# Cross-attention with a quantised feed-forward: the scales of x for tiles 8 to 15 on GpSimd, its rounding on ScalarE, and the bias in two parts

**Profiler page.** One profiled execution on the slowest core, in us unless ns is written; L12 is line 12 of the kernel. 1 busy time (PEld: TensorE's weight loads), 2 busy tenths in 40 slices (PEclk: granted clock), 3 DMA queues, 4 the chain that ended last, 5 costly groups with the idle time before them and its releaser, 6 DMA issues.

```text
span 144.6 us, 3126 instructions
## 1 busy us (share of the span) xinstructions
PE 131.7 (91%) x942; PEld 106.2 (73%) x942; DVE 123.4 (85%) x277; ACT 119.1 (82%) x392; POOL 107.6 (74%) x154
## 2 busy tenths in 40 slices
PE   4998999999999999999998998965779999999682
PEld 4986969889999999999998876522445565555571
DVE  0159689897897999997999959799999999999972
ACT  3039997999999999989998997697769999997640
POOL 7038224678979999999985989398678988987530
PEclk9999999999999999999999999999999999999999
DMA  4999999800000000000000000020334664566523
GB/s 125 284 342 394 389 367 371 301 6 7 0 0 2 0 7 0 0 0 5 0 2 0 5 0 0 0 65 8 73 75 113 152 154 128 128 164 146 151 78 103
DMA packets 22065, 14.98 MB, mean 104 GB/s; under 512 B 14305, under 2 KB 20642, under 8 KB 22050
## 3 DMA queue, kind: packets, MB, share of 16 engines
q1 hardware_dynamic: 21842, 14.68, 34.1%
q10 hardware_dynamic: 208, 0.12, 0.4%
HBM read 9.29 MB, written 2.10 MB: 79 GB/s over the span
## 4 chain that ended last, share of the span: by engine, by line
PE 25%; DVE 16%; ACT 6%; issue 3%; POOL 1%; DVEq 0%; POOLq 0%
PE twin L1187 13%; PE twin L1221 7%; ACT expd L502 4%; DVE h_amax L919 3%; DVE h_sb L915 2%; PE twin L1168 1%; DVE stats L724 1%; PE twin L1087 1%; DVE twin L683 1%; DVE pt_lo L703 1%; DVE h_sb L907 1%; DVE w_q L742 1%; DVE h_unit_down L844 1%; POOL h_rounded L390 1%; PE twin L1158 1%
## 5 line engine op out<-in xcount | busy, mean ns | idle before, releaser
L502 ACT ACTIVATE expd<-twin,exp_bias,rstd 128x77 f32<-128x77 f32 x128 | 51.5, 455 | 1.4 <-DVE exp_bias L693 1.3
L1187 PE MATMUL twin<-w_q,xq_t 128*128 128x512 bf16 x112 | 27.9, 379 | 4.5 <-DVE h_sb L915 2.9
L502 ACT ACTIVATION_READ_ACCUMULATOR expd<-twin,exp_bias,rstd 128x1 f32 x128 | 31.3, 245 | 0.0
L390 POOL TENSOR_SCALAR h_rounded<-h_sb,h_mul 128x1024 f32<-128x1024 f32 (+1 forms) x16 | 17.6, 1103 | 7.7 <-DVE h_mul L932 6.9
L333 POOL TENSOR_TENSOR probs<-expd,inv_sum 128x512 f32<-128x512 f32 x16 | 16.8, 1052 | 8.3 <-DVE inv_sum L698 8.2
L1087 PE MATMUL twin<-bw_hi,pt_hi 128*128 128x256 f32 x80 | 20.4, 290 | 0.4 <-DVE x_sb L718 0.4
L1187 PEld LDWEIGHTS twin<-w_q,xq_t 128*128 128x128 bf16 x112 | 9.4, 97 | 15.0 <-issue 5.2
L1087 PE MATMUL twin<-bw_lo,pt_hi 128*128 128x256 f32 x80 | 19.8, 283 | 0.0
L919 DVE TENSOR_REDUCE h_amax<-h_sb 128x1 f32<-128x1024 f32 x16 | 19.4, 1215 | 0.0
L578 ACT ACTIVATE g_sq<-g_relu 128x1024 f32<-128x1024 f32 x14 | 14.8, 1059 | 4.8 <-DVE h_sb L915 4.7
L915 DVE TENSOR_TENSOR h_sb<-twin,g_sq 128x1024 f32<-128x1024 f32 x14 | 17.0, 1217 | 0.0
(11 more groups left out here) (125 smaller groups left out, 307.4 us busy)
## 6 DMA issues: line engine op xcount, KB each, us to landing
xt_sb<-x_t SPq DMA_DIRECT2D x4, 512.0 KB, 10.3
x_sb<-x SPq DMA_DIRECT2D x8, 256.0 KB, 8.8
out<-x_sb SPq DMA_DIRECT2D x16, 128.0 KB, 2.1
w_sb<-wg_t SPq DMA_DIRECT2D x1, 1024.0 KB, 10.4
w_sb<-wu_t SPq DMA_DIRECT2D x1, 1024.0 KB, 14.1
w_sb<-wd_t SPq DMA_DIRECT2D x1, 1024.0 KB, 15.4
wq_sb<-wq_t SPq DMA_DIRECT2D x1, 512.0 KB, 5.5
wo_sb<-wo SPq DMA_DIRECT2D x1, 512.0 KB
```

The source lines that it names most:

```text
L390: pool.tensor_scalar(h_rounded[:, u, 0:n], h_sb[:, u, 0:n], h_mul[:, u:u + 1], MAGIC, ALU.mult, ALU.add).then_inc(hr_done, 1)
L502: last = act.activation(expd[:, u, h * CTX:(h + 1) * CTX], ps[:, col:col + CTX], ACT.Exp, bias=exp_bias[:, u, h:h + 1], scale=rstd[:, bass ...
L1187: last = pe.matmul(ff_place(t, kind)[:, f * HF:(f + 1) * HF], xq_t[:, u, k, :], w_q[:, 2 * kind + k, f * HF:(f + 1) * HF], start=(k == 0), ...
```

**Old kernel.**

| what | before |
|---|---|
| time, median of 3 (range) | 146.82 us (146.29 to 148.64) |
| the profiled execution: its time, its span | 147.08 us, 144.6 us |
| busy over the span | PE 131.7, DVE 123.4, ACT 119.1, POOL 107.6 us |
| granted TensorE clock | 1.00 |
| window 95 to 100 us, busy of 5.00 | PE 4.01, DVE 4.97, ACT 5.00, POOL 4.36 |
| window 100 to 105 us | PE 2.87, DVE 4.93, ACT 3.12, POOL 3.45 |
| window 105 to 110 us | PE 4.31, DVE 5.00, ACT 3.97, POOL 4.09 |
| window 115 to 120 us | PE 5.00, DVE 5.00, ACT 4.67, POOL 4.61 |
| VectorE's later scales from 99.46 us on, busy, in order | 0.83, 0.21, 0.18, 0.11, 0.17, 0.21, 0.20, 1.04, 0.15 us |
| VectorE's two later epsilons | 1.01 us at 86.86, 0.39 us at 95.12 |
| VectorE's largest magnitudes of h for tiles 1 to 5 start at | 95.42, 98.33, 101.79, 105.61, 108.42 us |
| the bias product of a batch | 0.61 us (two instructions on the row of 1x256 f32) |

**Reference program.**

```python
x = x + (softmax(layernorm(x) @ Wq @ (ctx @ Wk).T * SCALE) @ (ctx @ Wv)) @ Wo + bo   # per head, 8 heads of 64
z = layernorm(x)
# act_quant(x): s = 127 / max(|x| of the row, 1e-5);  round(x * s) / s
# weight_quant(w): s = 1 / max(mean |w|, 1e-5);       clip(round(w * s), -1, 1) / s
g = act_quant(z) @ weight_quant(w_gate).T
u = act_quant(z) @ weight_quant(w_up).T
h = square(relu(g)) * u
x = x + act_quant(h) @ weight_quant(w_down).T
```

**Change tried.** For tiles 8 to 15, in two groups (8 to 13 and 14 to 15), GpSimd computes the epsilon, the step of x, its third power, the multiplier and the two units of h; VectorE keeps two reciprocals for each group, and three operations on single columns in attention step 12. ScalarE rounds x for all tiles from 5 on, one in each of the feed-forward's steps 0 to 10, and copies the transposed x ahead of relu in steps 0 and 1. At the end VectorE's `finish` of tile 11 and the inverse of tile 14's step stand ahead of the last `gated` product. The bias is split by GpSimd into two parts in the type float32r, and two products of that type add it instead of one in float32.

```diff
-        def rounded_by_act(t):
-            return t > XG and t % 2 == 1
+        MIDDLE, TAIL_PAIR = slice(PER_BATCH, LAST - 1), slice(LAST - 1, TILES)
+
+        def later_group(tiles):
+
+            return 1 if tiles is MIDDLE else 2
...
                                    stats2[:, both, 1:2].to_broadcast([P, 2, D]),
                                    ALU.subtract).then_inc(xc_done, 1)
-            def invert_std2(first, end):
-
-                tiles = slice(first, end)
-                pool.wait_ge(ve2_done, 1 if first == 0 else 2 if first == PER_BATCH else 3)
+            def invert_std2(tiles):
                 pool.tensor_tensor(rstd2[:, tiles], var_eps2[:, tiles], minus_half[:, tiles],
                                    ALU.pow).then_inc(rstd2_done, 1)
+
+            def later_std2(tiles):
+                pool.wait_ge(stats2_done, tiles.stop // 2)
+                pool.tensor_scalar(var_eps2[:, tiles], stats2[:, tiles, 2], 1.0 / D, LN_EPS, ALU.mult,
+                                   ALU.add).then_inc(ve2_done, 1)
+                pool.wait_ge(ve2_done, later_group(tiles) + 1)
+                invert_std2(tiles)
+
+            def x_steps(tiles):
+
+                link = 4 * later_group(tiles) - 4
+                pool.wait_ge(xamax_done, tiles.stop // 2)
+                pool.wait_ge(rstd2_done, later_group(tiles) + 1)
+                pool.tensor_tensor(x_step[:, tiles], x_amax[:, tiles], rstd2[:, tiles], ALU.mult).then_inc(xlink, 1)
+                pool.wait_ge(xlink, link + 1)
+                pool.tensor_scalar(x_step[:, tiles], x_step[:, tiles], Q_EPS, 1.0 / QMAX, ALU.max,
+                                   ALU.mult).then_inc(xlink, 1)
+
+            def x_cubes(tiles):
+                link = 4 * later_group(tiles) - 4
+                pool.wait_ge(xlink, link + 2)
+                pool.tensor_tensor(x_cube[:, tiles], x_step[:, tiles], x_step[:, tiles], ALU.mult).then_inc(xlink, 1)
+                pool.wait_ge(xlink, link + 3)
+                pool.tensor_tensor(x_cube[:, tiles], x_cube[:, tiles], x_step[:, tiles], ALU.mult).then_inc(xlink, 1)
+
+            def x_muls(tiles):
+                pool.wait_ge(xinv_done, 2 * later_group(tiles) - 1)
+                pool.tensor_tensor(x_mul[:, tiles], x_inv[:, tiles], rstd2[:, tiles], ALU.mult).then_inc(xmul_done, 1)
+
+            def later_h_units(tiles):
+                pool.wait_ge(w_consts, 6)
+                pool.wait_ge(xinv_done, 2 * later_group(tiles))
+                pool.tensor_scalar(h_unit_down[:, tiles], x_cube[:, tiles], w_gain_down[:, 0:1], 1.0, ALU.mult,
+                                   ALU.mult).then_inc(hunit_done, 1)
+                pool.tensor_scalar(h_least[:, tiles], x_cube_inv[:, tiles], w_least[:, 0:1], 1.0, ALU.mult,
+                                   ALU.mult).then_inc(least_done, 1)
             def round_w(n):
...
             def step_h(t, u):
                 pool.wait_ge(hamax_done, t + 1)
-                if t % PER_BATCH == 0:
-                    pool.wait_ge(least_done, t // PER_BATCH + 1)
+                if t in (0, MIDDLE.start, TAIL_PAIR.start):
+                    pool.wait_ge(least_done, (0, MIDDLE.start, TAIL_PAIR.start).index(t) + 1)
                 if t >= 2:
                     pool.wait_ge(yunit_done, t - 1)
...
+            pool.wait_ge(o_in, 32)
+            pool.tensor_copy(bo_parts[:, 0, :], bo_sb[:, :]).then_inc(bo_split, 1)
+            pool.wait_ge(bo_split, 1)
+            pool.tensor_tensor(bo_parts[:, 1, :], bo_sb[:, :], bo_parts[:, 0, :].bitcast(F32),
+                               ALU.subtract).then_inc(bo_split, 1)
...
                 if t == 4 or t == 8:
                     invert_std(t // 4 + 1)
                 if t == 9:
-                    invert_std2(0, PER_BATCH)
+                    pool.wait_ge(ve2_done, 1)
+                    invert_std2(slice(0, PER_BATCH))
                 if t == TILES - 2:
                     pool.wait_ge(least_done, 1)
                     round_x(2, 0)
                 if t == 12:
                     narrow_w(4)
                 if t == TILES:
-                    invert_std2(PER_BATCH, LAST - 1)
+                    later_std2(MIDDLE)
                     round_x(4, 0)
+                    x_steps(MIDDLE)
+                    x_cubes(MIDDLE)
                     step_h(0, 0)
                     round_h(0, 0)
                     narrow_h(0, 0, 0)
             step_h(1, 1)
-            invert_std2(LAST - 1, TILES)
+            later_std2(TAIL_PAIR)
             round_h(1, 1)
             narrow_h(1, 1, 0)
+            x_muls(MIDDLE)
             step_h(2, 0)
-            round_x(6, 0)
+            x_steps(TAIL_PAIR)
             for t in range(2, TILES):
                 round_h(t, t % 2)
                 if 2 < t + 1 < LAST:
                     step_h(t + 1, (t + 1) % 2)
                 if t < FIRST_LATE:
                     narrow_h(t, t % 2, t // 2)
+                if t == 2:
+                    x_cubes(TAIL_PAIR)
                 if t == 3:
-                    pool.wait_ge(xcoef, 13)
-                    round_x(8, 0)
-                if t in (5, 7, 9):
-                    round_x(t + 5, 0)
+                    later_h_units(MIDDLE)
+                if t == 4:
+                    x_muls(TAIL_PAIR)
+                if t == 5:
+                    later_h_units(TAIL_PAIR)
         @block.scalar
         def _(act):
                 act.wait_ge(xqt_done, t - 1)
                 act.wait_ge(xc_done, t // 2 + 1)
-                act.wait_ge(xcoef, 8 * (t // PER_BATCH) + 5)
+                if t < PER_BATCH:
+                    act.wait_ge(xcoef, 5)
+                else:
+                    act.wait_ge(xmul_done, 1 if t < MIDDLE.stop else 2)
                 act.activation(x_rounded[:, u, :], xc_sb[:, t, :], ACT.Copy, bias=MAGIC,
-                               scale=x_mul[:, t:t + 1]).then_inc(xr_odd_done, 1)
+                               scale=x_mul[:, t:t + 1]).then_inc(xr_act_done, 1)
             def copy_ht(t):
                 act.wait_ge(ht_done, t - FIRST_LATE + 1)
                                bias=-F16_ZERO).then_inc(xqt_copied, 1)
             def unit_y(t, u):
+                if t in (MIDDLE.start, TAIL_PAIR.start):
+                    act.wait_ge(hunit_done, (MIDDLE.start, TAIL_PAIR.start).index(t) + 1)
                 act.wait_ge(hstep_done, t + 1)
                 act.activation(y_unit[:, t:t + 1], h_step[:, u:u + 1], ACT.Copy,
                                scale=h_unit_down[:, t:t + 1]).then_inc(yunit_done, 1)
             def ff_step(t, u):
+                if t < HALVED:
+                    copy_xqt(t + 3, 1 - u)
                 if inside(t + 2):
                     gate_relu(t + 2)
-                if inside(t + 3):
+                if t >= HALVED and inside(t + 3):
                     copy_xqt(t + 3, 1 - u)
                 if inside(t + 2):
                     gate_square(t + 2)
                 if 0 <= t <= FIRST_LATE:
                     unit_y(t, u)
-                if t == 0:
-                    round_x(5, 1)
-                if t in (2, 4, 6, 8, 10):
-                    round_x(t + 5, 1)
+                if inside(t + 5):
+                    round_x(t + 5, 1 - u)
...
                 dve.bn_stats(stats2[:, both, :].rearrange("p t s -> p (t s)"),
                              x_sb[:, both, :].rearrange("p t d -> p d t")).then_inc(stats2_done, 1)
-            def add_eps(first, end):
-                tiles = slice(first, end)
-                dve.wait_ge(stats2_done, end // 2)
+            def add_eps():
+                tiles = slice(0, PER_BATCH)
+                dve.wait_ge(stats2_done, PER_BATCH // 2)
                 dve.tensor_scalar(var_eps2[:, tiles], stats2[:, tiles, 2], 1.0 / D, LN_EPS, ALU.mult,
                                   ALU.add).then_inc(ve2_done, 1)
...
+            def invert_x(tiles):
+
+                group = later_group(tiles)
+                dve.wait_ge(xlink, 4 * group - 2)
+                dve.reciprocal(x_inv[:, tiles], x_step[:, tiles]).then_inc(xinv_done, 1)
+                dve.wait_ge(xlink, 4 * group)
+                dve.reciprocal(x_cube_inv[:, tiles], x_cube[:, tiles]).then_inc(xinv_done, 1)
...
                 dve.wait_ge(w_consts, 4)
                 dve.reciprocal(w_scale[:, 2:3], w_mean[:, 2:3]).then_inc(w_scaled, 1)
+            def later_consts():
+                dve.tensor_scalar(w_gain_down[:, 0:1], w_gain[:, 0:1], QMAX ** 3, w_mean[:, 2:3], ALU.mult, ALU.mult)
+                dve.reciprocal(w_tmp[:, 1:2], w_gain[:, 0:1]).then_inc(w_consts, 1)
+                dve.wait_ge(w_consts, 5)
+                dve.tensor_scalar(w_least[:, 0:1], w_tmp[:, 1:2], Q_EPS * QMAX ** -3, None,
+                                  ALU.mult).then_inc(w_consts, 1)
+
             dve.wait_ge(w_sum_done, 1)
             dve.tensor_scalar(w_mean[:, 0:2], bank[6][:, 0:2], 1.0 / (FF * D), Q_EPS, ALU.mult,
                               ALU.max).then_inc(w_consts, 1)
...
```

(98 more changed lines are left out.)

**Estimate beforehand.** VectorE was taken to bound the start of the feed-forward, then ScalarE. The terms -2.5 + 0.4 + 0.25 - 0.1 = -1.95 us, less a little for waits, gave -1.7: 145.1 us, range 143.8 to 146.6.

**After the run.** The edit saved 0.85% of the run time.

The kernel after took 145.62 us (median of 7 runs, 144.99 to 147.85) against 146.52 us for the kernel before in the same rounds (median of 7 runs, 146.29 to 148.64). It is 0.9915, 95% interval 0.9891 to 0.9940, which is 1.2 us less (0.0085 x 146.5). Faster, clear of noise, and under 2%.

A forecast was written before the change was run, and what follows sets the result against it.

The forecast's parts named there:

- VectorE sets the pace at the start of the feed-forward, and is freed of 3.4 us there: Feed-forward start: VectorE paces; replacing nine operations and two epsilons by four reciprocals frees it of about 3.4 us.
- The first 0.9 us lies ahead of GpSimd's new chain: Before the feed-forward: 0.9 us of VectorE's saving is lost, as five small operations fill GpSimd's 1.80 us idle time.
- ScalarE takes over the pace of the ramp: Early feed-forward tiles: with a rounding in each, ScalarE allows none faster than 2.83 us, giving back about 0.4 us.
- The middle loses 0.25 us by ScalarE's 2.83 us per tile: Feed-forward tiles after the early ones: a rounding in every tile costs 0.03 us on each of eight, 0.25 us.
- The bias in two parts gains 0.1 us: Bias addition: splitting it shortens a product of 0.61 us for each batch, counted as a 0.1 us gain.
- The new tail is neutral: End of the kernel: the new order moves 0.4 us of VectorE's work without removing it, counted as zero.
- the forecast for the start of the feed-forward (2.5 us less 0.4): Feed-forward start: about 2.5 us of VectorE's saving remains, of which ScalarE's pace gives back about 0.4 us.
- the small allowance for waits: Whole kernel: a little taken off the summed gain of 1.95 us for waits between engines, leaving 1.7 us.

The follow-up runs named there:

- other forms: Kernel before with two of VectorE's later scales (step of x, unit of h for the down product) written as scalar_tensor_tensor: 146.68 us, ratio 0.9999.

**Why the prediction was right, and where its steps were wrong.**

The time was forecast as 145.1 us (143.8 to 146.6) and came out at 145.62; direction and size are right (1.7 us forecast, 1.2 us measured). **The main cause of the measured gain is that the later scales of x left VectorE's line at the start of the feed-forward.** From VectorE's last inverse of attention to the largest magnitude of h of tile 5 the kernel took 23.71 us before and 21.49 us after, 2.2 us less. Most of it reaches the end only because ScalarE took the even roundings from GpSimd at the same time: with GpSimd's scales alone the kernel took 146.08 us (ratio 0.9957), as the middle then lost 1.06 us, with 0.80 us of waits for GpSimd in it; with the rounding alone it took 146.81 us (1.0001), and with the two together and nothing else 144.56 us (0.982, interval 0.976 to 0.988, beside 147.10 us for the kernel before on that chip; 2.0 us by the stretches of the traces). The new order of the tail gives 0.4 us back: from the largest magnitude of tile 14 to the last `finish` it is 8.20 us, and 7.81 us with the old order put back alone.

- **VectorE sets the pace at the start of the feed-forward, and is freed of 3.4 us there: right in kind.** All of the gain lies before tile 5, and 2.2 us of the 3.4 arrived.
- **"The first 0.9 us lies ahead of GpSimd's new chain", whose 1.80 us of idle time is filled, so it is lost: wrong.** The five small operations cost GpSimd about 1.5 us; 0.30 us of idle time is left, so VectorE's earlier arrival counts in full. Tile 1's magnitude came 0.89 us sooner. A small operation of 128x6 costs GpSimd 0.3 us from start to start; this could have been summed and compared with the 1.80 us.
- **ScalarE takes over the pace of the ramp, at 2.83 us per tile, giving back 0.4 us: the wrong engine, and the term was too small.** The ramp lost 1.0 us to GpSimd: VectorE waits 0.22, 0.26 and 0.52 us for its step and rounding of h. The tiles follow each other at 2.88, 3.00, 2.98 and 2.81 us. With GpSimd's own roundings left to it (the scales alone) these waits were 1.52 us, and 0.80 us more behind tile 5's magnitude.
- **The middle loses 0.25 us by ScalarE's 2.83 us per tile: about the right size, for a wrong reason.** With a rounding in every tile ScalarE keeps 2.78 us, and with the rounding alone the middle was 25.62 us, from 25.75. The 2.83 us read before had no idle time named in it and still was not what ScalarE needs. The loss of 0.42 us came in three tiles of the middle, which took 2.90, 2.91 and 3.09 us instead of 2.78 to 2.82: the first holds the two added reciprocals, the others a rounding of h by GpSimd that came late. In the last of the three, 0.7 instead of 0.4 us lie between the starts of VectorE's inverse and GpSimd's rounding, and the trace names no other releaser, so its cause stays open. This tile of 3.1 us is in all three profiles with the bias parts and the earlier copy, and not in the kernel with scales and rounding alone (tiles of 2.90, 2.78, 2.86, 2.78 us).
- **The bias in two parts gains 0.1 us: no gain shows.** The two instructions fell from 0.61 to 0.42 us, but from VectorE's first largest score to its last inverse of attention it is 68.62 us before and 68.65 us after. The other kernels with the old bias read 68.64 to 68.76 us, so 0.1 us could not be told apart here.
- **The new tail is neutral, as it moves 0.4 us and removes nothing: wrong.** It costs 0.5 us from tile 14's magnitude to tile 15's step (4.40 us against 3.90), and 0.4 us are left of it at the last `finish`. An instruction that half filled a wait was put where it makes one: it meets a down product that is not done, 0.16 us idle.

So the forecast for the start of the feed-forward (2.5 us less 0.4) meets the measured 2.2 us partly by luck: 0.9 us was gained that had been written off, and more than the 0.4 us was lost in the ramp. What makes the forecast 0.5 us too low is behind it: 0.5 us in the tail and 0.3 us more than expected in the middle and the bias, less the small allowance for waits.

The operations that left look, in part, like waiting. The Trainium skill's sentence that GpSimd shares its SBUF interfaces with VectorE (page "GPSIMD Engine Reference", section 8, Key points) fits the price of the operations that left: the three long ones before, 1.01, 0.83 and 1.04 us, end within 0.02 us of a GpSimd instruction, while two reciprocals of 128x6 in the kernel after took 0.18 and 0.15 us under a GpSimd instruction of 1.04 us. With two of the long ones written as scalar_tensor_tensor, again with two SBUF inputs, they took 0.84 and 1.03 us and the kernel the same time (ratio 0.9999). In the scales of tiles 0 to 7, which keep an operand in PSUM, a scalar_tensor_tensor on 128x8 took 0.15 us in the kernel before with a GpSimd instruction running for 0.8 us more. So it is shown that these two forms cost the same, where the long ones end, and that forms with an operand in PSUM are short; that sharing is why, is argued from this. Left untested is the rival remedy, the later scales on VectorE with their operands in PSUM.

**What to carry to other kernels.**

Moving small work off the engine that sets the pace pays only as far as the engine that gets it has idle time in the same stretch: sum the receiver's busy and idle time there, from start to start, before choosing the limit. Two parts of a change can be worth 0.4% and nothing alone and 1% or more together when one makes the room that the other needs, so parts are tested in pairs and not only alone. In a serial tail, look at what a moved instruction hid: a `finish` of 0.4 us, half of it in the shadow of a wait, made the next step 0.5 us later when it was moved out of it. And where a small VectorE operation is long, see what GpSimd runs at its end before counting the time as work.

**What the runs showed of the hardware that was not expected.**

- A VectorE operation on 128x8 elements takes 0.11 to 0.26 us in some places and 0.8 to 1.0 us in others. With their operands in SBUF and written as tensor_tensor, tensor_scalar or scalar_tensor_tensor the long ones all ended 0.01 to 0.02 us after a GpSimd instruction on 128x1024 elements, and so did the 128x6 epsilon of 1.01 us after one on 128x512. With an operand in PSUM a scalar_tensor_tensor on 128x8 took 0.15 us inside a GpSimd instruction of 1.05 us.
- The DMA transposes of h landed in 2.7 us (median) in the three kernels with VectorE's later scales (before, rounding alone, other forms) and in 3.1 us in all five profiles with GpSimd's. Their number and size are the same. The cause is not known; for tile 12's TensorE waited 1.36 to 1.49 us instead of 0.38 to 0.51 us, and the old tail then took 7.74 to 7.84 us instead of 7.69.
